# Second layer: the third norm's sum of feature halves on VectorE, ahead of its sum of squares, instead of on GpSimd

**Trace summary.** One profiled execution on the slowest core, in us unless ns is written; L12 is line 12 of the kernel. 1 busy time (PEld: TensorE's weight loads), 2 busy tenths in 40 slices (PEclk: granted clock), 3 DMA queues, 4 the chain that ended last, 5 costly groups with the idle time before them and its releaser, 6 DMA issues. The chain is left out here.

```text
span 2241.2 us, 30438 instructions
## 1 busy us (share of the span) xinstructions
PE 2107.6 (94%) x11280; PEld 1714.7 (77%) x11280; DVE 1433.2 (64%) x2620; ACT 1062.9 (47%) x1687; POOL 652.9 (29%) x460
## 2 busy tenths in 40 slices
PE   5899999999999999999999999995599999999985
PEld 5778887788877888778878788784478888888864
DVE  5456666666666666666665666652357878787864
ACT  4344444444444444444444444431456666666642
POOL 1123333233332333323333333332122323222221
PEclk8799999999999999999999999998699999999987
DMA  5000000000000000000000000001010101011100
GB/s 171 11 1 20 10 10 10 10 20 10 10 19 1 20 10 10 20 2 18 11 10 19 10 10 10 10 10 49 24 38 29 56 31 56 28 56 34 42 35 22
DMA packets 17983, 54.68 MB, mean 24 GB/s; under 512 B 3392, under 2 KB 3904, under 8 KB 17856
## 3 DMA queue, kind: packets, MB, share of 16 engines
q10 hardware_dynamic: 11520, 41.95, 5.3%
q1 hardware_dynamic: 6336, 11.06, 1.5%
HBM read 36.23 MB, written 16.78 MB: 24 GB/s over the span
## 5 line engine op out<-in xcount | busy, mean ns | idle before, releaser
L533 POOL TENSOR_TENSOR a_silu<-a_silu,a_route_w_spread 128x512 f32<-128x512 f32 x128 | 181.1, 1414 | 612.6 <-ACT a_silu L432 612.6
L432 ACT ACTIVATE a_silu<-a_bank 128x512 f32<-128x512 f32 x256 | 152.7, 596 | 319.0 <-PE a_bank L995 303.9
L537 POOL TENSOR_TENSOR a_act_sum<-a_silu 128x512 f32<-128x512 f32 x128 | 177.6, 1387 | 237.3 <-DVE a_silu L800 237.3
L443 ACT CAST a_act_sum_hi<-a_act_sum 128x512 fp32r<-128x512 f32 x128 | 79.0, 617 | 295.9 <-POOL a_act_sum L537 295.2
L792 DVE TENSOR_TENSOR a_silu<-a_bank,a_silu 128x512 f32<-128x512 f32 x128 | 88.3, 689 | 115.7 <-PE a_bank L52 115.6
L806 DVE TENSOR_TENSOR a_act_sum_lo<-a_act_sum,a_act_sum_hi 128x512 fp32r<-128x512 f32 x128 | 87.7, 685 | 103.6 <-ACT a_act_sum_hi L443 103.5
L796 DVE TENSOR_TENSOR a_act_lo<-a_silu,a_act_hi 128x512 fp32r<-128x512 f32 x128 | 122.4, 956 | 46.1 <-ACT a_act_hi L436 46.1
L800 DVE TENSOR_TENSOR a_silu<-a_bank,a_silu 128x512 f32<-128x512 f32 x128 | 87.5, 684 | 75.5 <-PE a_bank L995 74.3
L50 PE MATMUL a_bank<-a_h_hi,a_Wg_hi 128*128 128x512 f32 x256 | 112.8, 441 | 4.3 <-DVE mod L857 4.3
L993 PE MATMUL a_bank<-a_u_hi,a_B_hi 128*128 128x512 f32 x256 | 108.4, 423 | 0.0
L50 PE MATMUL a_bank<-a_h_hi,a_Wu_hi 128*128 128x512 f32 x256 | 102.7, 401 | 0.2 <-DVE a_silu L800 0.2
(11 more groups left out here) (341 smaller groups left out, 5958.9 us busy)
## 6 DMA issues: line engine op xcount, KB each, us to landing
a_x<-in_x ACTq DMA_DIRECT2D x16, 512.0 KB, 3.5
mid<-a_x ACTq DMA_DIRECT2D x16, 512.0 KB, 2.6
b_x<-mid ACTq DMA_DIRECT2D x16, 512.0 KB, 3.3
b_x_back<-mid ACTq DMA_DIRECT2D x16, 512.0 KB, 3.2
out<-b_x_back ACTq DMA_DIRECT2D x16, 512.0 KB, 2.6
a_route_w_spread<-in_wmod SPq DMA_DIRECT2D x4, 256.0 KB, 3.5
a_silu<-in_Wg SPq DMA_DIRECT2D x2, 512.0 KB, 4.5
a_silu<-in_wmod SPq DMA_DIRECT2D x4, 256.0 KB, 3.2
```

Of the source, the lines that this page charges most:

```text
L432: act.activation(sg[:, j, :], gate_ps[:, :], ACT.Silu).then_inc(s["silu"], 1)
L533: pool.tensor_tensor(sg[:, 1, :], sg[:, 1, :], rwbs[:, p, 1, :], ALU.mult).then_inc(s["sw"], 1)
L537: pool.tensor_tensor(cb[:, :], sg[:, 0, :], sg[:, 1, :], ALU.add).then_inc(s["comb"], 1)
```

**Starting point.**

- time, median of 3 runs: 2239.95 us (2239.25 to 2243.94)
- the profiled execution's own time: 2242.89 us
- its span: 2241.2 us
- TensorE matmuls busy: 2107.6 us (94%)
- VectorE busy: 1433.2 us (64%)
- ScalarE busy: 1062.9 us (47%)
- GpSimd busy: 652.9 us (29%)

**Task.**

```python
x = L0_attn_x
...
mod = (_silu(L1_c) @ L1_wmod).reshape(L1_c.shape[0], 6, 1, -1)
sa, ca, ga, sb, cb, gb = (mod[:, 0], mod[:, 1], mod[:, 2], mod[:, 3], mod[:, 4], mod[:, 5])
ga = (2 * (ga >= 0) - 1) * jnp.maximum(jnp.abs(ga), 0.25)
gb = (2 * (gb >= 0) - 1) * jnp.maximum(jnp.abs(gb), 0.25)
h = _layernorm(x, axis=-1) * (1 + ca) + sa
x = x + ga * _L1_attn_ref(h, L1_attn_qkv_w, ...)      # flow attention, 16 heads
h = _layernorm(x, axis=-1) * (1 + cb) + sb            # the norm that the change touches
x = x + gb * _L1_ffn_ref(h, L1_ffn_W_r, ...)          # token shift, three products

def _layernorm(x, axis=-1, eps=1e-05):
    m = jnp.mean(x, axis=axis, keepdims=True)
    v = jnp.var(x, axis=axis, keepdims=True)
    return (x - m) / jnp.sqrt(v + eps)
```

**Change tried.** The third norm's call of norm_presum moves from GpSimd's turn to VectorE's, right ahead of norm_presum_squares, together with its wait for the residual sum. GpSimd's turn now begins with norm_rstd.

```diff
@@ GpSimd, turn
                 if 3 in live:
-
-                    pool.wait_ge(s["attn"], i3 * KT + KT)
-                    norm_presum(pool, ln3, i3, xbs[:, r, :, :])
-                if 3 in live:
                     norm_rstd(pool, ln3, i3, minus_half)
                     pool.wait_ge(ln3.s_nmr, i3 + 1)
@@ VectorE, turn
                 if 0 in live:
                     norm_apply(dve, ln0, i, x, qkv_ps)
                 if 3 in live:
+                    dve.wait_ge(s["attn"], i3 * KT + KT)
+                    norm_presum(dve, ln3, i3, xbs[:, r, :, :])
                     norm_presum_squares(dve, ln3, i3)
```

**Outcome.** The kernel needs nearly the same time, 0.48% more.

The changed kernel takes 2251.48 us (median of 4 runs, 2251.09 to 2253.54) against 2239.6 us before (median of 4): a ratio of 1.0048, 95% interval 1.0034 to 1.0061, or 7.6 to 13.7 us of 2239.6. The direction is as forecast. The median lies 0.98 us above the forecast range. Of the kernel before, 21 further runs were taken beside the experiments; their median is 2243.28 us (2238.42 to 2244.51), and against that the change costs 8.2 us.

What follows compares the result with a forecast made beforehand. The prediction took VectorE's order to set the second layer's pace, though TensorE is busier. 13 turns x 0.60 us = 7.8 us, less the last turns' gain, net about +7.5 us, gave 2247.5 us, range 2244.0 to 2250.5 us.

Steps and rivals of the forecast that it cites:

- GpSimd's 2.21 us were off the path: Second layer's turn: GpSimd's addition ended at 1961.06, before the sum of squares at 1963.01, so removing its 2.21 us frees nothing.
- the price is that of its twin: VectorE, ahead of the sum of squares: the added addition costs 0.60 us start to start, or 0.68 us alone.
- TensorE passes the delay on behind h_lo: TensorE, in order behind h_lo for the query and key products, should pass VectorE's delay on to the next turn.
- it is paid in 13 turns, 7.8 us in all: Steady turns 3 to 15 of the second layer: 13 x 0.60 us = 7.8 us, up to 8.8 us with 0.68 us.
- The count of 13 waits: TensorE's weight load waits for h_lo 13 times, taken as the steady turns 3 to 15; 0.34 us in the turn shown.
- one or two of the last three turns give back 0.5 us each: Last three turns: TensorE's sums wait for additions; replacing 2.2 us by 0.7 us returns 0.5 us in one or two turns.
- the delay of h_lo might be regained before the next turn: VectorE's gaps elsewhere absorb the addition, last turns gain about 1 us: about 2239 us; within 0.2% 0.09, faster 0.03.
- The net of 7.5 us: Whole kernel: the steady turns' cost less the last turns' gain, about +7.5 us; chance 0.88 of slower by over 0.2%.

**Why the prediction was right, and where it was off.**

The main cause is VectorE's added instruction of 0.68 us ahead of the results that TensorE waits for in each turn: a sum of squares, a reciprocal, and last h_lo, the tile that the query and key products need. It lengthened each steady turn from 36.60 to 37.19 us. Put on VectorE while GpSimd kept its own addition, it gave the same 37.19 us; with the addition on neither engine the turn took 36.58 us; and with the same VectorE instruction later in the turn, where VectorE waits for ScalarE, 36.59 us. So neither taking the work from GpSimd nor the amount of VectorE's work made the kernel slower, but the place of the instruction between the residual sum and h_lo.

The forecast's steps, one by one:

- That GpSimd's 2.21 us were off the path, because GpSimd ended at 1961.06 us and the sum of squares that TensorE also needs at 1963.01 us: right. Taking the addition away altogether left the kernel at a ratio of 0.9989 to 1.0007.
- That the price is that of its twin, 0.60 us from start to start rather than 0.68 us of duration: right. The period grew by 0.59 us. The Trainium skill, "VectorE: DVE Perf Modes", section "The TRN2 errata — SBUF-src ops pay a fixed extra latency per instruction", gives 691 ns for such a float32 addition of 512 elements; the trace agrees for a single one, with 0.68 us.
- That TensorE passes the delay on behind h_lo: right in effect. TensorE met it earlier in its order, with new idle times of 0.25 and 0.41 us ahead of two other VectorE results; its wait for h_lo stayed at 0.35 us.
- That it is paid in 13 turns, 7.8 us in all: right in size. The period shows it for the 11 turns from 4 to 15, 6.45 us. In the profiles h_lo of turn 15 stands 7.57 us later in the second layer than before, but 1.12 us of that are there by turn 4, in a stretch that differs by up to 2.8 us between runs, so they are not shown to be the change's. The count of 13 waits that the forecast gave as support fitted by luck: one is turn 2's, where the third norm does not run yet, and turn 3 has none.
- That one or two of the last three turns give back 0.5 us each, since TensorE's sums wait there twice for GpSimd's addition and three times for VectorE's: the waits were misread. All but 0.7 us of the 24.4 and of the 23.7 us are one pause at the layer's start, and in the last turns only turn 18 waits, 0.70 us. The three turns gave 0.00, 0.21 and 0.12 us from the residual sum to the norm's statistics. VectorE did come free 0.5 us earlier in turn 16, and spent it waiting for TensorE's key-value product (1.27 us instead of 0.77 us). The whole end of the layer, from h_lo of turn 15, was 0.69 us shorter, about as much as was forecast. But it was as short (126.5 us) with GpSimd's addition kept and another added late in VectorE's turn, so the gain is not shown to be the change's.
- That the delay of h_lo might be regained before the next turn, the strongest way to no change: it was not. VectorE's wait for ScalarE ahead of its square of the keys came to 73.0 us over 16 turns in both profiles, since the event that ends it came later by the same amount.
- The net of 7.5 us and the forecast of 2247.5 us: the second layer itself grew by 6.9 us in the profiles. The measured median is 4.0 us above the forecast. What failed there is the base of the sum, not a term of it: the forecast added 7.5 us to a median of three runs, 2239.95 us, while 21 later runs of the kernel before have a median of 2243.28 us. From that base the same sum gives 2250.8 us, and 2251.48 us was measured. The range was drawn around the mechanism alone and left no room for a base that varies by 6 us between runs. Among those 21 runs time goes with TensorE's mean granted clock: the three with 0.969 or 0.970 took 2238.42 to 2241.06 us, the 18 with 0.967 or 0.968 took 2242.01 us or more.

Why GpSimd's addition was long without hurting: in the steady turn it started at 1958.85 us, beside VectorE's scaling of the values (1958.69 to 1959.90 us), and lasted 2.21 us, while the shortest of the third norm's 16 took 1.31 us, in turn 18. The kernel before:

```profile
1958.69 1.21 DVE L1474 TENSOR_TENSOR b_v_tokens<-b_v_tokens,b_conserved_exp 128x1024 f32<-128x1024 f32 x1
...
2202.38 1.31 POOL L89 TENSOR_TENSOR b_ln_xs<-b_x_back 128x512 f32<-128x512 f32 x1 [9.82 <-DVE b_x_back L1466]
```

So in the steady turn GpSimd seems to be the one that waited. In turn 16 the order was the other way: the sum of squares began 1.05 us after GpSimd's addition, lasted 1.70 us instead of 0.68 us, and ended 0.56 us after it. The Trainium skill, "SBUF — State Buffer", section "Who interferes with whom", says that a VectorE instruction with two inputs in SBUF contends with a GpSimd instruction that reads SBUF, for a port pair that is an exclusive lock, and that the order of issue decides which of them blocks. Both pairs of rows agree with it: the one that began later was the long one.

**What to carry to other kernels.**

An instruction that moves from an idle engine to a busy one costs its start-to-start time once for each turn, if it lands between the event that starts a chain and the tile that the next engine waits for; elsewhere in the same engine's order it may cost nothing (here 0.59 us or nothing, for the same instruction). So look for the stretch of the receiving engine's order in which it waits for nothing but its own results, and count the turns. Look up each wait of a total at its own time before it is put down to a turn: here 23.7 of 24.4 us were one pause at the layer's start. And before a change of some tenths of a per cent is put on a base, see how far the runs of that base lie apart.

**What the runs showed that was not expected.**

The stretch ahead of the steady turns differs between runs by up to 2.8 us, more than the forecast's term for the last turns. In the second layer h_lo of turn 4 came 140.83 us after the layer's first sum of squares in the kernel before, and 138.00 us after it with the addition placed late. The stage rows of 1640 to 1680 us show a granted clock that falls at other moments, first of the kernel before, then of the kernel with the late addition (us, busy us and instructions of PE, PEld, DVE, ACT and POOL, granted clock, DMA share, GB/s):

```profile
1640.00:1650.00 10.00, 7.68 (x36) 6.21 (x34) 5.26 (x8) 6.33 (x10) 3.16 (x2) 0.83 0.25 85
1650.00:1660.00 10.00, 9.65 (x99) 7.80 (x97) 2.97 (x7) 5.08 (x9) 0.00 (x0) 1.00 0.01 2
1660.00:1670.00 10.00, 9.38 (x69) 7.77 (x69) 7.72 (x21) 7.00 (x14) 3.22 (x2) 1.00 0.12 39
1670.00:1680.00 10.00, 10.00 (x61) 9.33 (x60) 7.53 (x15) 5.83 (x10) 5.51 (x3) 0.83 0.20 68
```

```profile
1640.00:1650.00 10.00, 8.29 (x51) 6.58 (x53) 4.75 (x8) 7.29 (x13) 3.15 (x2) 1.00 0.23 84
1650.00:1660.00 10.00, 9.65 (x96) 8.21 (x89) 3.72 (x11) 4.90 (x9) 1.02 (x1) 0.90 0.01 2
1660.00:1670.00 10.00, 9.80 (x72) 8.21 (x70) 7.06 (x16) 7.60 (x14) 2.19 (x1) 0.93 0.16 52
1670.00:1680.00 10.00, 10.00 (x79) 8.55 (x83) 8.37 (x15) 5.68 (x9) 5.53 (x3) 1.00 0.17 54
```

A mean below 1.00 says that a part of the stretch ran at the lower of the two levels, 1.2 GHz. The kernel before has two such parts, one between 1640 and 1650 us and one between 1670 and 1680 us (mean 0.83 in both), and in the second TensorE is busy without a gap. The other kernel has them only between 1650 and 1670 us (0.90 and 0.93), and from 1670 to 1680 us its TensorE runs at 2.4 GHz. VectorE's late addition does not stand ahead of any of these stretches (its first one started at 1691.19 us), so the difference is one between runs and not of the kernel.

The five profiles fall into two groups by the mean clock from 1640 to 1650 us. With 0.83, h_lo of turn 3 came 102.91 us after the layer's first sum of squares in the kernel before, 103.61 us in the changed one and 102.83 us with the addition on neither engine. With 1.00 it came after 101.77 us with VectorE's addition alone and after 101.51 us with the late one. That the low clock makes up these differences and the 2.8 us is read from such rows and was not tried.
